# One decoder layer on one core: the sink as a spare key slot, the cross value bias in the output bias, a shorter routing, and the shared FFN products moved ahead

**Trace summary.** How to read it: one execution, slowest core, us unless ns; L and a number is a source line. 1 busy time by engine, 2 the same in 40 slices (tenths; PEclk the granted TensorE clock), 3 DMA queues, 4 the chain that set the end, 5 groups by cost and what they waited for, 6 DMA issues and landing times. The chain is left out here.

```text
span 1192.3 us, 40439 instructions
## 1 busy us (share of the span) xinstructions
PE 987.2 (83%) x11747; PEld 734.6 (62%) x11748; DVE 920.7 (77%) x2809; ACT 758.8 (64%) x2268; POOL 547.9 (46%) x1110
## 2 busy tenths in 40 slices
PE   4888998889889988998899889988998388888820
PEld 2566666667667666776676666766766256665610
DVE  2588888888888888888888888888888434454448
ACT  3687777777777777777777777777675134444400
POOL 2144444444444444444444444444444347777740
PEclk9999999999999999999999999999899689999965
DMA  4000000000000000000000000000002133333349
GB/s 165 10 20 17 17 17 22 17 17 17 22 17 17 17 22 17 17 17 21 18 17 17 20 20 17 17 19 20 15 14 53 40 94 102 106 104 104 104 146 312
DMA packets 69214, 55.15 MB, mean 46 GB/s; under 512 B 10432, under 2 KB 63424, under 8 KB 69184
## 3 DMA queue, kind: packets, MB, share of 16 engines
q1 hardware_dynamic: 50944, 31.58, 9.4%
q0 software_dynamic: 8704, 17.91, 4.5%
q10 hardware_dynamic: 9536, 5.30, 1.5%
HBM read 32.66 MB, written 24.20 MB: 48 GB/s over the span
## 5 line engine op out<-in xcount | busy, mean ns | idle before, releaser
L961 POOL TENSOR_SCALAR var_ln<-mv_ln 128x1 f32<-128x1 f32 x192 | 36.3, 189 | 342.5 <-DVE mv_ln L724 338.1
L352 PE MATMUL PS<-k_x,q_x 32*128 32x480 f32 x512 | 140.9, 627 | 61.8 <-ACT z_s L600 61.8
L993 POOL DMA_INDIRECT sent_rows<-rows_sent,row_i x128 | 130.5, 1019 | 94.3 <-DVE row_i L846 70.1
L589 ACT ACTIVATE e_x<-PS 120x512 f32<-120x512 f32 x256 | 147.6, 613 | 34.4 <-PE PS L364 28.7
L1007 POOL DMA_INDIRECT made_rows<-rows_out,rows_in x144 | 137.9, 957 | 64.6 <-issue 38.1
L739 DVE TENSOR_TENSOR z_x<-PS,max_x 128x960 f32<-128x960 f32 x128 | 147.4, 1152 | 8.1
L364 PE MATMUL PS<-pack_first,z_x 128*120 128x128 f32 x1024 | 150.7, 282 | 1.6 <-DVE z_x L739 1.6
L732 DVE TENSOR_REDUCE max_x<-PS 128x8 f32<-128x960 f32 x128 | 147.2, 1150 | 2.5 <-PE PS L352 2.4
L364 PEld LDWEIGHTS PS<-pack_first,z_x 128*120 128x120 f32 x1024 | 119.1, 142 | 14.2 <-issue 12.3
L600 ACT ACTIVATE z_s<-PS,nmax_s 128x64 f32<-128x64 f32 x512 | 111.6, 329 | 20.4 <-DVE nmax_s L751 20.3
L964 POOL TENSOR_TENSOR rstd_ln<-var_ln,minus_half 128x1 f32<-128x1 f32 x192 | 106.4, 554 | 30.0 <-POOL var_ln L961 29.8
(11 more groups left out here) (145 smaller groups left out, 2381.8 us busy)
## 6 DMA issues: line engine op xcount, KB each, us to landing
rows_in<-sent_rows SPq DMA_DIRECT2D x144, 64.5 KB
back<-made_rows SPq DMA_DIRECT2D x32, 256.0 KB, 5.1
X<-x SPq DMA_DIRECT2D x64, 64.0 KB, 1.8
out<-X ACTq DMA_DIRECT2D x32, 128.0 KB, 4.6
ctx_now<-ctx SPq DMA_DIRECT2D x64, 60.0 KB, 1.8
made_rows<-rows_out,rows_in POOLq DMA_INDIRECT x144, 2.3
w_up<-gate_up SPq DMA_DIRECT2D x1, 2048.0 KB, 8.0
sent_rows<-rows_sent,row_i POOLq DMA_INDIRECT x128, 2.4
```

The source lines that it names most:

```text
L352: mm = pe.matmul(SC[1 - half][:, b, 0:4 * SK], q_x[32 * g:32 * g + 32, :], k_x[32 * g:32 * g + 32, :, :].rearrange("p h k -> p (h k)"), st ...
L589: nc.scalar.activation(e_x[0:SK, 4 * c:4 * c + 4, :], TR[c % 2][0:SK, :].rearrange("p (h q) -> p h q", q=P), ACT.Exp, scale=1.0 / XD ** 0. ...
L993: nc.gpsimd.indirect_dma_start(sent[:, :], bass.IndirectOffsetOnAxis(row_i[:, s:s + 1], 0), rows_sent[:, s, :], None).then_inc(S["f_sent"] ...
```

**Old kernel.**

- median of three: 1192.54 us (1192.21 to 1193.56)
- profiled execution: time, span: 1194.14 us, 1192.3 us
- busy share of the span: TensorE 83%, VectorE 77%, ScalarE 64%, GpSimd 46%
- TensorE's clock, mean of the span: 0.947 of full speed
- longest waits on VectorE, 200 to 800 us: GpSimd for the means of the norms 206.0 us; ScalarE for the top logits 62.5 us in 42 waits

**Reference program.**

```
x = x + self_attn(layernorm(x))       # 64 x 128 tokens, D 128; 8 heads, 2 KV heads, window 32
#   attn = exp(s - m) / (sum exp(s - m) + exp(sink - m)),  m = max(max s, sink)
x = x + cross_attn(layernorm(x), ctx) # 16 heads of 8, 120 context rows for each tile, softmax
#   V = ctx @ wv.T + bv;  out = (softmax(Q K / sqrt 8) V) @ wo.T + bo
x = x + ffn(layernorm(x))
#   logits = x @ router.T; top 2 of 16 experts with sigmoid gates
#   + a shared FFN of width 256: (silu(x Wg) * (x Wu)) Wd
```

**Modification.** The first key slot of each window of 64 is always masked by the band; it now carries the sink: ScalarE leaves that column out, GpSimd writes the sink less the maximum into it, and its value row is multiplied by zero, so that the sink's own exponential and its product on TensorE go. The cross value bias is multiplied by the output weights once at the start and added to the output bias; the copy of the cross values to SBUF moves from VectorE to ScalarE. The routing takes indices and row numbers without casts, and the rank products take the two hot rows one by one. TensorE issues the shared FFN's products ahead of the second cross scores, and VectorE copies the logits ahead of the first subtraction.

```diff
+    small[:, 43] = p % (2 * WIN) != 0
...
+            pe.transpose(M1[:, P:2 * P], bx_v, ident[:]).then_inc(S["xo_bT"], 1)
+            pe.wait_ge(S["xo_b"], 1)
+            pe.matmul(M1[:, 0:D], tn_x[:], w_xo[:], start=True, stop=True).then_inc(S["xo_ps"], 1)
+            pe.wait_ge(S["xo_b"], 2)
...
                     pe.matmul(M1[:, 0:E], xT_f[:], w_router[:], start=True, stop=True).then_inc(S["f_lg_ps"], 1)
-                if runs("cross", i):
-                    read(("s_z", n_s, 1), ("x_z", b_x, 2))
-                    cross_scores(1)
                 if runs("ffn", i):
                     wait(pe, "f_logit", n_f)
                     for c in range(4):
                         mm = pe.matmul(M1[:, c * P:(c + 1) * P], w_shared[:, c * P:(c + 1) * P], xT_f[:], start=True, stop=True)
                     mm.then_inc(S["f_gu_ps"], 1)
+                if runs("cross", i):
+                    read(("s_z", n_s, 1), ("x_z", b_x, 2))
+                    cross_scores(1)
                 if runs("self", i):
                     wait(pe, "s_z", n_s)
+                    wait(pe, "s_z0", n_s)
...
-                    wait(pe, "f_hots", n_f)
+                    wait(pe, "f_hot", n_f)
                     read(("x_v", n_x, 1), ("s_v", n_s, 1), ("f_base", b_f, 1))
-                    pe.matmul(M3[:, 0:E], tri[:, 0, :], hots[:], start=True, stop=True)
-                    pe.matmul(M3[:, E:2 * E], tri[:, 1, :], hots[:], start=True, stop=True).then_inc(S["f_rank_ps"], 1)
+                    for part in range(2):
+                        for s in range(2):
+                            mm = pe.matmul(M3[:, part * E:(part + 1) * E], tri[:, part, :], hot[:, s, :], start=(s == 0), stop=(s == 1))
+                    mm.then_inc(S["f_rank_ps"], 1)
                 if runs("self", i):
                     wait(pe, "s_e", n_s)
-                    wait(pe, "s_esink", n_s)
                     wait(pe, "s_v", n_s)
                     read(("x_done", n_xo, 1), ("s_done", b_s, 1))
                     for b in range(P // WIN):
                         for g in range(4):
                             pe.matmul(M0[32 * g:32 * g + 32, b * WIN:(b + 1) * WIN], v_s[:, b, g // 2, :], e_s[:, g, b * WIN:(b + 1) * WIN],
                                       start=True, stop=True, tile_position=(0, 32 * g))
-                    pe.matmul(M0[:, P:2 * P], esink[:].rearrange("p h d -> p (h d)"), ident[:],
-                              start=True, stop=False)
                     for g in range(4):
                         mm = pe.matmul(M0[32 * g:32 * g + 32, P:2 * P], ones_s[:], e_s[:, g, :],
-                                       start=False, stop=True, tile_position=(0, 32 * g))
+                                       start=True, stop=True, tile_position=(0, 32 * g))
                     mm.then_inc(S["s_pv"], 1)
...
-                        z = nc.scalar.activation(z_s[:, h, :], SC[0][:, h // 4, (h % 4) * 2 * WIN:(h % 4 + 1) * 2 * WIN], ACT.Identity, bias=nmax_s[:, h:h + 1])
+                        z = nc.scalar.activation(z_s[:, h, 1:], SC[0][:, h // 4, (h % 4) * 2 * WIN + 1:(h % 4 + 1) * 2 * WIN], ACT.Identity, bias=nmax_s[:, h:h + 1])
                     z.then_inc(S["s_z"], 1)
                 if runs("xproj", i):
                     normed("ln2", 1, ("x_T_ps", before("xproj", i), 1))
-                if runs("self", i):
-                    wait(act, "s_max", n_s)
-                    wait(act, "s_pv", before("self", i))
-                    nc.scalar.activation(esink[:], nmax_s[:].rearrange("p (h a) -> p h a", a=1).to_broadcast([P, H, HD]), ACT.Exp, bias=sink).then_inc(S["s_esink"], 1)
...
                     nc.scalar.copy(xcT[:], M2[:, 0:P + SK]).then_inc(S["x_T"], 1)
+                if runs("cross", i):
+                    wait(act, "x_v_ps", n_x)
+                    wait(act, "x_pv", before("cross", i))
+                    nc.scalar.copy(own_block(v_x), M3[0:SK, 0:P].rearrange("p (m a d) -> p m a d", a=2, d=XD)).then_inc(S["x_v"], 1)
...
+            nc.vector.tensor_scalar(b_vm[:], b_v, not_sink, None, ALU.mult).then_inc(S["s_const"], 1)
             dve.wait_ge(S["s_const"], CONSTANTS)
+            dve.wait_ge(S["xo_bT"], 1)
+            nc.vector.tensor_copy(tn_x[:], M1[:, P:2 * P]).then_inc(S["xo_b"], 1)
+            dve.wait_ge(S["xo_ps"], 1)
+            nc.vector.tensor_tensor(b_xo[:], M1[:, 0:D], bx_o, ALU.add).then_inc(S["xo_b"], 1)
...
                     cross_max(0)
-                    cross_less(0)
                 if runs("ffn", i):
                     wait(dve, "f_lg_ps", n_f)
                     wait(dve, "f_topi", b_f)
                     nc.vector.tensor_copy(logit[:], M1[:, 0:E]).then_inc(S["f_logit"], 1)
+                if runs("cross", i):
+                    cross_less(0)
...
-                    nc.vector.tensor_copy(top_f[:], top_i[:, 0:2]).then_inc(S["f_topf"], 1)
-                if runs("ffn", i):
-                    wait(dve, "f_topf", n_f)
+                    wait(dve, "f_rank_ps", b_f)
                     nc.vector.tensor_tensor(hot[:], iota_e.rearrange("p (a e) -> p a e", a=1).to_broadcast([P, 2, E]),
-                                            top_f[:].rearrange("p (s a) -> p s a", a=1).to_broadcast([P, 2, E]), ALU.is_equal).then_inc(S["f_hot"], 1)
+                                            top_i[:, 0:2].rearrange("p (s a) -> p s a", a=1).to_broadcast([P, 2, E]), ALU.is_equal).then_inc(S["f_hot"], 1)
                 if runs("cross", i):
                     cross_max(1)
-                if runs("ffn", i):
-                    wait(dve, "f_hot", n_f)
-                    wait(dve, "f_rank_ps", b_f)
-                    nc.vector.tensor_tensor(hots[:], hot[:, 0, :], hot[:, 1, :], ALU.add).then_inc(S["f_hots"], 1)
-                if runs("cross", i):
-                    wait(dve, "x_v_ps", n_x)
-                    wait(dve, "x_pv", n_xo)
-                    nc.vector.tensor_tensor(own_block(v_x), M3[0:SK, 0:P].rearrange("p (m a d) -> p m a d", a=2, d=XD),
-                                            bx_v[0:SK, :].rearrange("p (m a d) -> p m a d", a=2, d=XD), ALU.add).then_inc(S["x_v"], 1)
                 if runs("cross", i):
                     cross_less(1)
...
-                    nc.vector.tensor_reduce(row_f[:], picked[:], AX.X, ALU.add).then_inc(S["f_rowf"], 1)
-                    wait(dve, "f_rowf", n_f)
                     wait(dve, "f_sent", b_f, 32)
-                    nc.vector.tensor_copy(row_i[:], row_f[:]).then_inc(S["f_row"], 1)
+                    nc.vector.tensor_reduce(row_i[:], picked[:], AX.X, ALU.max).then_inc(S["f_row"], 1)
...
-                        v = nc.vector.tensor_tensor(v_s[rows, :, :, hl * HD:(hl + 1) * HD], M3[rows, 0:P].rearrange("p (b h d) -> p b h d", h=KV, d=HD),
-                                                    b_v[rows, :].rearrange("p (a h d) -> p a h d", a=1, h=KV).to_broadcast([64, P // WIN, KV, HD]), ALU.add)
+                        v = nc.vector.scalar_tensor_tensor(out=v_s[rows, :, :, hl * HD:(hl + 1) * HD], in0=M3[rows, 0:P].rearrange("p (b h d) -> p b h d", h=KV, d=HD), scalar=not_sink[rows, :],
+                                                           in1=b_vm[rows, :].rearrange("p (a h d) -> p a h d", a=1, h=KV).to_broadcast([64, P // WIN, KV, HD]), op0=ALU.mult, op1=ALU.add)
...
+                if runs("self", i):
+                    wait(pool, "s_max", done("self", i))
+                    wait(pool, "s_tr", before("self", i))
+                    nc.gpsimd.tensor_tensor(z_s[:, :, 0:1], nmax_s[:].rearrange("p (h a) -> p h a", a=1), sink.rearrange("p (h a) -> p h a", a=1).to_broadcast([P, H, 1]), ALU.add).then_inc(S["s_z0"], 1)
...
-                    nc.gpsimd.tensor_tensor(xb_x[:], tile(X, "xout", i), bx_o[:], ALU.add).then_inc(S["x_xb"], 1)
+                    nc.gpsimd.tensor_tensor(xb_x[:], tile(X, "xout", i), b_xo[:], ALU.add).then_inc(S["x_xb"], 1)
```

More of the change, by code:

```diff
@@ L59 @@
 AHEAD = 4
-CONSTANTS = 13
+CONSTANTS = 14
 EARLY = 6
@@ L130, in decoder_program @@
         block_no, step_no = small[:, 0:2], small[:, 42:43]
+        not_sink = small[:, 43:44]
         minus_half = sb("minus_half", [P, 1])
         dest = sb("dest", [P, TILES, 2], U32)
-        bk_half = sb("bk_half", [P, 4]); bxk_half = sb("bxk_half", [P, 4]); minus_sink = sb("minus_sink", [P, 1])
+        bk_half = sb("bk_half", [P, 4]); bxk_half = sb("bxk_half", [P, 4]); minus_sink = sb("minus_sink", [P, 1]); b_vm = sb("b_vm", [P, KV * HD]); b_xo = sb("b_xo", [P, D])
         ones_s = sb("ones_s", [P, 32])
@@ L148, in decoder_program @@
         v_s = sb("v_s", [P, P // WIN, KV, 32])
-        rowmax = sb("rowmax", [P, H]); nmax_s = sb("nmax_s", [P, H]); esink = sb("esink", [P, H, HD]); z_s = sb("z_s", [P, H, 2 * WIN]); e_s = sb("e_s", [P, H // 2, P])
+        rowmax = sb("rowmax", [P, H]); nmax_s = sb("nmax_s", [P, H]); z_s = sb("z_s", [P, H, 2 * WIN]); e_s = sb("e_s", [P, H // 2, P])
```

(20 more changed lines are left out.)

**Predicted.** The prediction took VectorE's in-order list to bound the loop: about 0.65 us saved in each of 64 steps is 42 us, less 1 to 2 us for the folded bias, giving 1152 us, 8 times in 10 between 1135 and 1173 us.

**After the run.** Run time went down by 5.2%.

The changed kernel takes 1131.03 us (median of four, 1129.82 to 1132.77) against 1193.05 us for the kernel before on the same chip: a ratio of 0.948, 95% interval 0.9466 to 0.9493, 62 us less. The forecast was 1152 us, in a range of 1135 to 1173 us.

What follows compares the result with a forecast made beforehand.

Steps and rivals of the forecast that it cites:

- The step that failed: Loop over the tiles: VectorE sets the pace, working nearly without a gap, its only wait on another engine 0.22 us.
- The shared products ahead of the cross scores: TensorE, ahead of the second cross scores: the shared FFN's products fill idle time and should be free.
- The gain in a step: Each of the 64 loop steps shortens by about 0.65 us, 42 us in all.
- TensorE's shorter chain: TensorE's chain to the shared FFN's output shortens by about 0.6 to 0.7 us, slightly less than VectorE's list.
- VectorE's shorter list: VectorE in a step: four operations of 0.78 us busy time go, taking about 0.75 us off its list.
- the chain's terms: TensorE: idle time 0.51 us and sink's product 0.49 us go; value copy 0.27 us and rank products 0.2 us count against.
- the waits that the forecast set against this overlap: VectorE: waits of one result on the next also go, giving back about the 0.1 us that neighbours overlap.
- The bias folded at the start: Before the loop: folding the cross value bias into the output bias adds 1 to 2 us once.
- the value copy on ScalarE: ScalarE, ahead of the copy TensorE's projections wait for: the moved value copy takes 0.27 us, like a similar copy.
- The part behind the steps: After the loop: the expert part does not change.
- The other side: ScalarE and TensorE ring becomes the pace, each step 0.25 us longer, 1208 us; chance of slower 0.04.
- The 0.2 us that the forecast put on two more of them: TensorE in each step: two more rank products cost an estimated 0.2 us.

Runs made afterwards that it cites:

- The four operations alone: Kernel before with index cast, hot-row sum, cross-value bias and row-number cast taken off VectorE, sink and order as before: 1184.05 us, ratio 0.9944.

**Why the prediction was right in direction and too cautious.**

**Main cause.** The kernel went from 1193.05 to 1131.03 us because the steady step of the loop (a step at full clock) fell from 13.81 to 12.98 us (44.8 us over the 54 steps measured) and because TensorE's clock no longer falls (15.3 us over the same steps). Before, the granted clock went from 1.00 to 0.50, from 2.4 to 1.2 GHz, for some 3 us at a time, twice in about every eighth step and the one behind it, after a wait of 1.0 us ahead of the second cross scores. The shared FFN's products now fill that wait. With that move undone in the changed kernel, the steady step was only 0.08 us longer, but the clock fell again and ten executions took 1155 to 1192 us; with four unread products put in the reopened wait it took 1135.87 us. Without the move, most of what the shorter step gives is lost to the clock in nearly all executions (median 1182.32 us).

On this the Trainium skill, TensorE: Matmul & The Clock Gate, section "A second HAM failure mode: psum-queue depth-cycling", tells of a kernel that goes round PSUM banks, in which TensorE idles briefly but often between groups of products and its clock swings between its two states. The runs here agree in part: the clock swings with no wait longer than 1.02 us in each 13.81 us, and the swings stop when that wait is filled; but with the move alone a wait of 0.88 us in each step, at another place, left it at 1.00.

**The step that failed** is the first: that in the loop VectorE sets the pace and each step is the one read, 13.81 us. It was read from a stretch of two steps at full clock. Seven times in 54 steps TensorE's half clock set the pace, and this was not in the sum, so that the move that ends it was put at nothing. The profile before had the signs. Its wait list has VectorE waiting for the rank products in five of 43 steps only:

```profile
DVE place L822 <- PE PS L454: 2.8, 5, 0.6
```

And operations that run once in a step came 42 times in 600 us (the bias of the cross values, for one), where steps of 13.81 us would have put at least 43 there; the mean step between the two loads was 14.09 us (761.12 us over 54).

**The shared products ahead of the cross scores** were taken to fill idle time and be free. They were free, and more: in the kernel before, that move alone gave 1178.33 us against 1192.32 us, and 20.0 us over the 54 steps.

**The size of the miss.** At 0.65 us a step the forecast comes to 35.1 us over these 54 steps, and 60.1 us were measured. Of the 25.0 us between them, 15.3 us are the clock's and 9.7 us the steady step's.

**The gain in a step** was put at 0.65 us and measured 0.83 us. The forecast held TensorE's shorter chain (0.6 to 0.7 us) against VectorE's shorter list (0.75 us) and took the smaller. They are not alternatives, but stretches one behind the other, and both were priced too high: added up as they are named, the chain's terms (0.51 and 0.49 us less 0.27 and 0.2 us) give 0.53 us. From the cross residual to the shared FFN's residual the step is TensorE's: there the sink's product and the wait around it gave 0.53 us (3.62 to 3.09), and taking the cast of the row numbers off VectorE gave nothing as long as the sink's product stood (still 3.62 us). In the rest VectorE's list counts: 0.35 us from the index cast, the sum of the hot rows and the values, 0.09 us from the logit copy. The sum and the values, 0.45 us of busy time, gave 0.17 us there, since they overlapped their neighbours; the waits that the forecast set against this overlap did not make up for it. With 0.13 us lost to the masked copies the stretches add up to the 0.83 us, but for 0.01 us. The four operations alone left the step at 13.58 us; the changed kernel with the sink of before took 13.39 us a step and 1158.44 us.

**Terms that were off.** The masked copy of the self values was not in the sum; it costs 0.06 us more, twice (283 to 345 ns), 0.13 us in a step. The bias folded at the start was put at 1 to 2 us; it puts the first statistics of the norms 2.65 us later (7.09 to 9.74 us), but by the 7th context load the changed kernel was 1.31 us ahead. **Terms that held:** the value copy on ScalarE takes 0.29 us (0.27 forecast) and lengthens nothing, since TensorE still waits 0.31 us for the cross residual behind it. The comparison with integer indices takes 193 ns, as it did with cast ones. By the Trainium skill, VectorE: DVE Perf Modes, section "Specifications", integer operands are converted in the engine, and this row agrees. The part behind the steps did not change, as forecast: from the 61st context load to the end it is 331.4 us in both kernels.

**The other side**, that the new copy and the extra rank products become the pace, did not happen: the rank products took 0.25 us for four and ended before the wait for the cross residual did. The 0.2 us that the forecast put on two more of them stood on no row; in the kernel before, the two took 0.20 us together, so two more cost 0.05 us.

**Left open:** why the clock falls in one step of about eight when the busy times of the steps before it are equal to a hundredth of a microsecond; and which idle time brings the falls on. It is neither TensorE's idle time in a step as a whole nor its longest wait alone: with the move alone the step has 1.26 us of idle time, 0.88 us of it in one wait, and no falls; the changed kernel with the move undone has 0.99 us, 0.91 us of it in one wait, and falls every two to eight steps. With the four operations alone (1.20 us and 1.02 us) they came every twelve or thirteen steps. Open too are 0.11 us of VectorE in that kernel.

**What to carry to other kernels.**

Compare the mean step with the step in the timeline: when they differ, find the odd steps and read the granted clock there before pricing anything. An engine that is ahead of the others and waits a microsecond in each step can cost more than its wait: here four products that nobody reads, put into that wait, gave 12.6 us, and the four operations taken off VectorE alone gave 8.3 us. Cut the step into stretches, say for each which engine ends it, and add the savings by stretch; a saving in a stretch that another engine ends is only a longer wait.

**What was not expected of the hardware.**

TensorE's clock fell to half although the engine was 89% busy (12.29 of 13.81 us), with no wait over about a microsecond in a step. With a shorter step of 13.06 us, and a wait of 0.91 us at the same place, it fell more often, up to every second step, and the time of one and the same kernel spread over 37 us between executions. Adding 1.14 us of products to each of its steps made the kernel before 12.6 us faster.
